# Other order of experts, powers, folds and statistics at both ends of a perceiver kernel

### Which function is being tuned?

```python
x = x + xattn(ctx_1024, layernorm(x))   # 16 heads of 64, softmax over 1601 + 64 keys
x = x + attn(layernorm(x))              # 16 heads, softmax(A1) - lam * softmax(A2), causal, RMS norm of each head
x = x + ffn(layernorm(x))

def ffn(x):                             # 8 experts, the 2 best of each row
    logits = x @ gate_w.T + gate_b
    logits = where(among_top_2(logits), logits, -inf)
    gate_score = softmax(logits)
    expert_out = einsum('bsd,edo->bseo', x, expert_w) + expert_b
    return einsum('bseo,bse->bso', expert_out, gate_score)
```

### What was edited?

- Tail, experts: VectorE's work of an odd tile is cut into `weigh_experts` and `close_experts` (the bias), and a new semaphore `ex_read` gives its banks back to TensorE ahead of the bias; tile 5 has the OA banks in place of tile 7; the second gating stands ahead of tile 3's weighing; TensorE and VectorE have another order of experts, biases and gate transposes; ScalarE turns the second gates ahead of scaling tile 6.
- Tail, GpSimd and ScalarE: the power for tile 0 stands ahead of the last batch's normalisation, the low part of its outputs ahead of the power for tile 1, the high part at the head of turn 2.
- Last slot: sums and statistics of the early tiles stand one to two units earlier, their normalisation one unit earlier.
- Start: value folds and their largest value stand ahead of the first maxima, the second batch's statistics behind the fourth maximum, GpSimd's and ScalarE's orders follow; output maps are spread otherwise over the maxima.
- Each batch's first scores wait for the two halves of the shift row one by one.

```diff
--- before.py
+++ after.py
@@ -412,15 +412,18 @@
-        def largest_of_all(pe, k):
-
+        def largest_turned(pe, k):
             pe.wait_ge(amax_rdy.sem, k + 1)
-            row, column = AMAX_OUT[k]
+            row, _ = AMAX_OUT[k]
             n = k + 1
...
             ins.then_inc(amax_row.sem, 1)
+
+        def largest_spread(pe, k):
+            _, column = AMAX_OUT[k]
+            n = k + 1
             pe.wait_ge(amax_one.sem, k + 1)
...
@@ -620,13 +625,12 @@
                 early_sums(dve, 0)
-                link(early_sums(dve, 1))
+                early_sums(dve, 1).then_inc(x1_read.sem, 1)
+                dve.wait_ge(x1_read.sem, 1)
+                for t in range(0, 3):
+                    nc.vector.bn_stats(st[:, t, :], xres[:, t, :])
             if u == X1_AT + 1:
-                nc.vector.bn_stats(st[:, 0, :], xres[:, 0, :]).then_inc(x1_read.sem, 1)
-                for t in range(1, 5):
-                    nc.vector.bn_stats(st[:, t, :], xres[:, t, :])
-            if u == X1_AT + 2:
-                for t in range(5, EARLY):
+                for t in range(3, EARLY):
                     ins = nc.vector.bn_stats(st[:, t, :], xres[:, t, :])
@@ -887,18 +891,22 @@
-            def weigh_experts(t, half):
-
-                if half == 0:
+            def weigh_experts(t, first, stop):
+                if first == 0:
                     dve.wait_ge(ex_mm.sem, t + 1)
-                for e in range(4 * half, 4 * half + 4):
+                for e in range(first, stop):
                     acc = xres[:, t, :] if e == 0 else xb[:, t, :]
...
                                                          lg[:, 7, t, e:e + 1], acc, ALU.mult, ALU.add)
-                    link(ins)
-                if half == 1:
-                    dve.wait_ge(ex_bias.sem, t + 1)
-                    nc.vector.tensor_tensor(xb[:, t, :], W[t % 2][:, 0:128], xb[:, t, :], ALU.add).then_inc(ex_odd.sem, 1)
+                    if e < NE - 1:
+                        link(ins)
+                    else:
+                        ins.then_inc(ex_read.sem, 1)
+                        dve.wait_ge(ex_read.sem, t // 2 + 1)
+
+            def close_experts(t):
+                dve.wait_ge(ex_bias.sem, t + 1)
+                nc.vector.tensor_tensor(xb[:, t, :], W[t % 2][:, 0:128], xb[:, t, :], ALU.add).then_inc(ex_odd.sem, 1)
@@ -935,23 +943,26 @@
             ln_normalise(dve, TB - 2).then_inc(ta["h2"].sem, 1)
-            weigh_experts(1, 0)
+            weigh_experts(1, 0, 4)
             side_reads(TB)
-            weigh_experts(1, 1)
+            weigh_experts(1, 4, 6)
             ln_normalise(dve, TB - 1).then_inc(ta["h2"].sem, 1)
+            weigh_experts(1, 6, NE)
             add_bias(0)
-            weigh_experts(3, 0)
+            close_experts(1)
             side_reads(SIDES)
...
             second1()
-            weigh_experts(3, 1)
             add_bias(2)
-            weigh_experts(5, 0)
-            weigh_experts(5, 1)
+            weigh_experts(3, 0, NE)
+            close_experts(3)
+            weigh_experts(5, 0, NE)
             add_bias(4)
-            weigh_experts(7, 0)
+            close_experts(5)
+            weigh_experts(7, 0, 4)
             add_bias(6)
-            weigh_experts(7, 1)
+            weigh_experts(7, 4, NE)
+            close_experts(7)
@@ -960,15 +971,14 @@
             denominators(pool, nc.gpsimd, LAST)
+            inverse_rms(Turn(0))
             normalise_outputs(pool, nc.gpsimd, LAST)
-            for n in range(TB):
+            outputs_low(pool, nc.gpsimd, LAST)
+            for n in range(1, TB):
                 inverse_rms(Turn(n))
-                if n > 0:
-                    ln_deviation(pool, n - 1)
+                ln_deviation(pool, n - 1)
                 if n == X1_SIDE:
                     ln_deviation(pool, TB)
-                if n == 1:
-                    outputs_low(pool, nc.gpsimd, LAST)
             ln_deviation(pool, TB - 1)
@@ -1054,6 +1064,11 @@
                     side_copies(m - 1)
+                if m == 2:
+                    for k in range(2):
+                        outputs_high(LAST, k)
+                if m == TB - 1:
+                    exp(t, 1)
                 if m - 1 == PJ_SIDE:
@@ -1066,11 +1081,8 @@
                 weights(t, 3)
-                if m + 1 < TB:
+                if m + 2 < TB:
                     exp(t.plus(1), 1)
-                if m == 1:
-                    for k in range(2):
-                        outputs_high(LAST, k)
             gate_exponentials(0)
@@ -1082,8 +1094,8 @@
             wait(act, "gates", Turn(1))
+            gate_columns(1)
             scale_experts(6)
-            gate_columns(1)
@@ -1102,13 +1114,13 @@
         def expert_banks(t):
-            if t == TB - 1:
+            if t == 5:
                 return [OA[:, k, :] for k in range(2)]
...
-            return ((0, 0, 0, 4), (1, 128, 4, 1)) if g == 0 else ((1, 128, 5, 3),)
+            return ((0, 0, 0, 4), (1, 128, 4, 1)) if g == 0 else ((0, 128, 5, 3),)
@@ -1195,12 +1207,12 @@
                     pe.wait_ge(ta["shifted"].sem, ta["shifted"].upto(Turn(TB - 1), t))
-                elif t == TB - 1:
+                elif t == 5:
                     wait(pe, "side1_out", side(SIDES))
...
                 else:
-                    pe.wait_ge(ex_odd.sem, t // 2)
+                    pe.wait_ge(ex_read.sem, 1 if t == 3 else 2)
                 for c in range(2):
@@ -1218,7 +1230,7 @@
                 if g == 1:
-                    pe.wait_ge(ex_odd.sem, 2)
+                    pe.wait_ge(ex_xb.sem, 2)
                 for bank, at, t, n in gate_places(g):
@@ -1268,24 +1280,25 @@
             side_products(TB)
+            experts(2)
             wait(pe, "gt", Turn(0))
...
             expert_bias(1)
-            experts(2)
             side_transposes(SIDES)
             side_products(SIDES)
+            experts(3)
             expert_bias(2)
-            experts(3)
             expert_bias(3)
             experts(4)
+            experts(5)
+            gate_transposes(1)
+            experts(6)
+            wait(pe, "gt", Turn(1))
             expert_bias(4)
-            experts(5)
-            experts(6)
+            expert_bias(5)
             experts(7)
-            gate_transposes(1)
-            wait(pe, "gt", Turn(1))
-            for t in range(5, TB):
-                expert_bias(t)
+            expert_bias(6)
+            expert_bias(7)
@@ -1469,7 +1482,7 @@
                                                ALU.mult, ALU.subtract).then_inc(g_rdy.sem, 1)
-            statistics_next(0, 6)
+            amax_values(0)
@@ -1560,9 +1573,9 @@
                         early_variances(dve, link, u)
-                    if b is LAST and u == H_AT - 2:
+                    if b is LAST and u == X1_AT + 2:
                         normalise_tiles(dve, range(0, 4))
-                    if b is LAST and u == H_AT - 1:
+                    if b is LAST and u == X1_AT + 3:
                         normalise_tiles(dve, range(4, EARLY)).then_inc(ta["h"].sem, 1)
@@ -1571,21 +1584,18 @@
             first_maxima(0)
-            statistics_next(6, TILES)
+            link(amax_values(1))
+            nc.vector.tensor_tensor(amax[:, 0:1], amax[:, 0:1], amax[:, 1:2], ALU.max).then_inc(amax_rdy.sem, 1)
             queries_low(Turn(0), 1)
             first_maxima(1)
-            amax_values(0)
+            largest_of_rows(dve, 1)
             first_maxima(2)
-            link(amax_values(1))
-            nc.vector.tensor_tensor(amax[:, 0:1], amax[:, 0:1], amax[:, 1:2], ALU.max).then_inc(amax_rdy.sem, 1)
+            wo_scale()
+            queries_low(Turn(0), 2)
             first_maxima(3)
-            largest_of_rows(dve, 1)
-            queries_low(Turn(0), 2)
-            wo_scale()
-            for n in range(4, 7):
-                first_maxima(n)
+            statistics_next(0, TILES)
             queries_low(Turn(0), 3)
-            for n in range(7, 2 * 8):
+            for n in range(4, 2 * 8):
                 first_maxima(n)
@@ -1709,8 +1719,6 @@
                   .then_inc(g_rdy_latents.sem, 1)
-            inverse_deviation_ctx(Turn(1))
-            pool.wait_ge(rstd_ctx.sem, rstd_ctx.upto(Turn(1)))
@@ -1726,16 +1734,24 @@
-            normalise_next(0, 6)
-            for g in range(WO_GROUPS):
-                if g == 2:
-                    normalise_next(6, TILES)
+            def output_map_low(g):
                 pool.wait_ge(wo_hi_done.sem, g + 1)
...
                   .then_inc(wo_lo_done.sem, 1)
+
             pool.wait_ge(lk_hi_done.sem, 1)
...
             pool.wait_ge(lk_done.sem, 1)
+            output_map_low(0)
+            inverse_deviation_ctx(Turn(1))
+            pool.wait_ge(rstd_ctx.sem, rstd_ctx.upto(Turn(1)))
+            output_map_low(1)
+            normalise_next(0, 6)
+            output_map_low(2)
+            output_map_low(3)
+            normalise_next(6, TILES)
```

(50 more changed lines are left out.)

### What did one profiled run look like?

One profiled execution on the slowest core, in us unless ns is written; L12 is line 12 of the kernel. 1 busy time (PEld: TensorE's weight loads), 2 busy tenths in 40 slices (PEclk: granted clock), 3 DMA queues, 4 the chain that ended last, 5 costly groups with the idle time before them and its releaser, 6 DMA issues.

```text
span 980.6 us, 20490 instructions
## 1 busy us (share of the span) xinstructions
PE 925.7 (94%) x8246; PEld 497.7 (51%) x8246; DVE 795.9 (81%) x1591; ACT 701.2 (72%) x1003; POOL 377.5 (38%) x376
## 2 busy tenths in 40 slices
PE   8679999999999999999999999999999998979985
PEld 5444445454545454545454545454545454557642
DVE  5969798989798989898979797979897845768945
ACT  4576778786878787878787787878787667545531
POOL 6562134433443435343434333434342304163342
PEclk9799999999999999999999999999999999979977
DMA  6212030302120303030212121121212000000000
GB/s 207 70 21 61 6 86 11 82 12 81 12 80 13 81 12 81 12 81 18 74 22 72 30 63 37 56 35 59 42 39 37 22 2 22 23 3 23 2 6 16
DMA packets 74565, 41.95 MB, mean 43 GB/s; under 512 B 62276, under 2 KB 69864, under 8 KB 74472
## 3 DMA queue, kind: packets, MB, share of 16 engines
q1 hardware_dynamic: 74184, 39.60, 16.2%
q10 hardware_dynamic: 288, 1.05, 0.3%
HBM read 25.98 MB, written 0.59 MB: 27 GB/s over the span
## 4 chain that ended last, share of the span: by engine, by line
PE 79%; DVE 12%; ACT 4%; issue 2%; POOL 1%; DMA 1%; POOLq 0%; ACTq 0%; DVEq 0%
PE S L2122 9%; PE S L2113 9%; PE OA L2146 9%; PE S L2116 8%; PE OA L2152 8%; PE OA L2149 8%; PE WW L2058 8%; PE WW L2085 1%; PE WW L2086 1%; PE WW L2087 1%; PE WW L2045 1%; PE S L1205 1%; DVE region L1517 1%; PE WW L2047 1%; PE WW L2046 1%
## 5 line engine op out<-in xcount | busy, mean ns | idle before, releaser
L1833 ACT ACTIVATE region<-S,sigma 128x1024 f16<-128x1024 f32 x208 | 231.6, 1113 | 142.2 <-PE S L2122 142.2
L1517 DVE TENSOR_TENSOR region<-S,region 128x1024 f16<-128x1024 f32 x208 | 252.4, 1214 | 47.7 <-ACT S L1837 47.6
L1505 DVE TENSOR_REDUCE mx<-WW 128x1 f32<-128x512 f32 (+1 forms) x480 | 262.6, 583 | 29.6 <-PE WW L2058 22.4
L1837 ACT ACTIVATE S<-S,sigma 128x1024 f32<-128x1024 f32 x208 | 224.3, 1078 | 0.0
L1652 POOL TENSOR_TENSOR xk<-raw,xk 128x508 f16<-128x508 f32 x64 | 63.3, 998 | 170.6 <-DVE xk L1384 170.6
L2058 PE MATMUL WW<-xT,region 128*128 128x512 f16 x360 | 124.8, 381 | 4.1 <-DVE region L1496 2.1
L2113 PE MATMUL S<-region,xT 128*128 128x512 f16 (+1 forms) x416 | 124.7, 381 | 3.4 <-DVE region L1517 1.7
L2122 PE MATMUL S<-region,xT 128*128 128x512 f16 (+1 forms) x416 | 124.2, 380 | 0.0
L2116 PE MATMUL S<-region,xT 128*128 128x512 f16 (+1 forms) x416 | 124.2, 380 | 0.0
L2146 PE MATMUL OA<-region,xk 128*128 128x512 f16 (+1 forms) x416 | 123.9, 379 | 0.0
L2149 PE MATMUL OA<-region,xk 128*128 128x512 f16 (+1 forms) x416 | 123.7, 379 | 0.0
(11 more groups left out here) (315 smaller groups left out, 1851.0 us busy)
## 6 DMA issues: line engine op xcount, KB each, us to landing
raw<-ctx SPq DMA_DIRECT2D x16, 768.0 KB
rb<-inv_dram SPq DMA_DIRECT2D x16, 512.0 KB, 3.5
xT<-xk SPq DMA_TRANSPOSE x48, 3.2
left_row<-left_pT SPq DMA_DIRECT2D x48, 2.0 KB
raw<-ctx SPq DMA_DIRECT2D x16, 32.5 KB
WO_lo<-L_xattn_Wq ACTq DMA_DIRECT2D x1, 512.0 KB, 3.8
WO_hi<-L_xattn_Wkv ACTq DMA_DIRECT2D x1, 512.0 KB, 4.7
lx<-x SPq DMA_DIRECT2D x1, 512.0 KB, 6.3
```

What stands on the lines that cost most here:

```text
L1505: nc.vector.tensor_reduce(mx[:, r, c:c + 1], W[BANK[("m", n)]][:, 0:width], AX.X, ALU.max)\
L1517: nc.vector.tensor_tensor(p_lo[k], src, p_hi[k], ALU.subtract).then_inc(lo_done.sem, 1)
L1833: nc.scalar.activation(p_hi[k], src, ACT.Exp, scale=sigma[:, 0:1])
L1837: nc.scalar.activation(src, src, ACT.Exp, scale=sigma[:, 0:1]).then_inc(e_done.sem, 1)
```

### What were the times without the change?

| | us |
|---|---|
| time, median of 3 runs (lowest to highest) | 978.41 (977.25 to 979.66) |
| the profiled execution's own time | 982.4 |
| span of the profiled execution | 980.6 |
| PE busy | 925.7 (94%) |
| DVE busy | 795.9 (81%) |
| ACT busy | 701.2 (72%) |
| POOL busy | 377.5 (38%) |

### Faster or slower?

Faster: a run takes 2.3% less time than it did.

| | before | after |
|---|---|---|
| median of the runs, us | 978.71 (977.25 to 979.66, 4 runs) | 957.01 (953.46 to 957.68, 4 runs) |
| ratio of the runs | | 0.9772, 95% interval 0.9745 to 0.9799 |
| span of the profiled execution, us | 980.6 | 955.3 |

What follows compares the result with a forecast made beforehand. The prediction took TensorE to bound the middle batches and engines waiting for each other to limit both ends: 978.4 - 8 (last tiles) - 1 (first tail tiles) - 1.5 (start) = about 968 us, 8 times in 10 between 962.5 and 973.5 us.

Steps and rivals of the forecast that it cites:

- the last slot: Slot before the tail: its earlier sums, statistics and normalisation had no term in the forecast's sum.
- the first tail tiles: Tail's first tiles: the power ahead saves up to 3 us, the next tile's power comes later; 1 us counted.
- the last tiles: Tail's end: gating fills VectorE's idle 8.94 us, banks are released without the add, TensorE hardly stops; 8 us counted.
- the shift row: Start of each middle batch: waiting for its halves separately removes no work, so nothing gained.
- The power ahead of the normalisation: First tail tiles, GpSimd: VectorE waits for the power behind the outputs' normalisation; moving it ahead saves up to 3 us.
- The low parts ahead of the next tile's power: First tail tiles: the next tile's power stands behind the outputs' low part, cutting up to 3 us to 1 us.
- two tiles at the higher clock: Last tiles, TensorE: two tiles' experts come at the higher clock, 2 x 1.5 us gained.
- the 5.16 us wait made the clock fall: Last tiles: TensorE's clock falls at its bias-product wait; experts take 1.98 us before it, 3.48 us at the lower clock.
- The middle batches: Batches between the two ends: TensorE is the limit, so the change gives nothing.
- The start: Kernel's beginning: earlier value folds can win at most 3.2 us; 1.5 us counted.
- the idle 3.2 us of VectorE: Start: VectorE is busy 16.81 of 20 us; in the rest maxima and output maps wait for each other.

### Why was the prediction wrong?

The direction was right and the size was not: about 968 us was forecast (962.5 to 973.5), 957.01 us was measured. The main cause of the measured gain is that waits at the end of the loop and in the tail went, and with some of them stretches at TensorE's lower clock: with the last slot alone changed the kernel took 973.0 us (6.3 less), with the first tail tiles alone 971.5 us (8.6 less), with the last tiles alone 973.7 us (6.5 less). A fourth part, the wait for the shift row cut in two, brought 2.6 us. The prediction found the last tiles, missed the last slot and the shift row, and missed most of the first tail tiles.

- **The last slot was given nothing. This step failed outright.** The move of sums, statistics and normalisation by one to two units had no term in the sum. TensorE waited there 2.73 us for the normalised tiles and 1.21 us for the statistics, and behind the longer wait 3.7 us of the trace had a granted clock of 0.56; together 5.9 us between the two traces. The table of busy time by stretch shows it in the trace of before, where TensorE was busy 59.88 of 60 us in the middle batches and 35.78 of 40 us here:

```profile
160.00:220.00 60.00, 59.88 (x625) 31.94 (x624) 50.08 (x97) 47.75 (x64) 22.11 (x20) 1.00 0.18 43
790.00:830.00 40.00, 35.78 (x275) 19.31 (x272) 21.91 (x40) 27.39 (x33) 10.90 (x7) 0.96 0.05 14
```

- **The power ahead of the normalisation was counted as at most 3 us, less 2 for the next tile's power behind the low parts. This term was mis-sized.** The 3 us are about the power's own length (2.9 us); what counted was how late the power came. Its input was ready at 857.10 and it started at 863.82, 6.7 us later: GpSimd first stood until 858.92 for the transfer of the inverse rows (8.84 us in all) and then spent 5.0 us on the normalisation. VectorE lost 6.15 us by it and TensorE 3.92 us, and the matmuls behind ran at a granted clock of 0.51, which had no term at all. The power alone brought 5.1 us by the runs and 6.15 us by the traces.
- **The low parts ahead of the next tile's power were to take back 2 us.** This term was too large: they held VectorE up by 0.64 us. Together with the moves that came with them (ScalarE's high parts behind the copy that TensorE waits for, and the late exponentials of tile 7) they brought 2.45 us more in the traces; behind ScalarE's copy a wait of TensorE of 2.14 us became 0.25, and eight matmuls took 1.16 us in place of 1.83.
- **The last tiles were given 8 us; alone the part brought 6.5. The size was about right, a reason was not.** The two profiled executions have 7.7 us here, but six executions of the old order took 33.3 to 36.3 us from tile 7's transposes to the last instruction of a compute engine, and the one of before is among the longest; the new order took 28.9 and 29.0 us, so it brought 4.4 to 7.4 us. That the forecast's 8 us stands so near to 7.7 is in part luck. The waits of 5.16 us (TensorE) and 8.94 us (VectorE) did shorten by the new order, which is the part that was right: TensorE's idle time from the transposes to the end fell from 13.5 to 6.9 us. But 3 us of the forecast were to come from two tiles at the higher clock, on the reading that the 5.16 us wait made the clock fall. The 3.48 us of tile 3 stand ahead of that wait (952.96 against 963.93), and tile 2 ahead of them took 3.78 us: the clock was at the lower level over tiles 2 and 3 already, came back for tile 4 (1.98 us) and was low again behind the wait. TensorE's time for the experts of tiles 2 to 7 is 17.3 us before (3.78 + 3.48 + 1.98 + 6.17 + 1.88) and 17.4 us after (3.78 + 3.76 + 3.78 + 2.15 + 1.98 + 1.98): nothing came from the clock. Tile 4, at the higher level before, is at the lower one after, and in four other executions of the old order tile 3 was at the higher level too. In its place came the very end, which the forecast had no term for: before, the gate transposes, their copy and the biases of tiles 5 to 7 stood behind the last experts, and VectorE ended 5.5 us behind these (972.5 to 978.0); after, it ended 3.6 us behind them (949.7 to 953.3).
- **The middle batches were given nothing, because TensorE is bound there.** It is, but "busy" does not say without gaps: at each batch's beginning TensorE stood 0.21 us until the second half of the shift row was copied, too little to stand in the list of waits, and again at every batch. With the two waits split and nothing else changed the kernel took 976.9 us against 979.8, a ratio of 0.9973 (0.9951 to 0.9995). The interval nearly reaches 1, but the traces are clear: from the first scores to the last slot the two kernels with split waits took 724.7 us each, six without them 726.9 to 727.9.
- **The start was given 1.5 us and brought none** (980.6 us against 979.8 alone, ratio 0.9990 to 1.0025). The step took the idle 3.2 us of VectorE for time to be won. The output maps did start 5 us earlier, but the statistics that they displaced became one block in which TensorE waited 3.90 us, and the maxima, which end last, ended where they had.

TensorE's clock here is what the profile's rows grant. The Trainium skill (TensorE: Matmul & The Clock Gate, "HAM oscillation — how this bites in real kernels") describes a loop in which each wait for a transfer lets the clock fall to half before the next piece of work. The trace agrees at two places, where TensorE waited for another engine: 0.56 behind the 2.9 us of standing in the last slot and 0.51 behind the 3.92 us in the first tail tiles.

How much of the last slot's 5.9 us is clock and how much is wait was read from the traces (3.9 us of waits, about 2 of clock) and not run by itself. Nor was it tried which of the three moves that came with the power (the low parts ahead of the next power, ScalarE's high parts behind the copy, the late exponentials of tile 7) brought the 2.45 us. The rows have 1.4 us of it up to tile 7's last subtraction of maxima, which points to ScalarE's high parts, and 1.1 us behind it, where the late exponentials act; but there TensorE also had a granted clock of 0.87 without these moves and 1.00 with them, so that cause stays open.

### What carries over to other kernels?

Price a moved instruction by when its input is ready, when it starts, and what its engine does in between: an engine that stands in order before a wait for a transfer looks occupied in the source and is idle in the trace. Look behind every wait of TensorE for work at the lower clock, and ahead of it too, for the clock may have been low already; in the last slot here this work was worth about half as much as the waits. A stage that is busy 99.8% may still have a short gap at each repetition, to be found from the distances between starts and not from the list of waits; and a term that is left at nothing should have been looked at in the table of busy time by stretch first. Where several kernels share a stretch unchanged, their traces tell how much that stretch varies by itself: here 1.0 us over some 700 us in one place and 3 us over 35 us in another.

### What did the runs show of the hardware?

A VectorE instruction on one column can take as long as a GpSimd instruction beside it: the 128x1 product in the start took 2.10 us from 41.33, beside GpSimd's subtraction of 2.12 us from 41.29, and 0.17 us before the change, where GpSimd ran scalings of 0.45 us each:

```profile
47.42 0.17 DVE L1478 TENSOR_TENSOR wscale<-wscale 128x1 f32<-128x1 f32 x1
```

The Trainium skill (SBUF — State Buffer, "Who interferes with whom") says that a VectorE instruction with two inputs in SBUF contends with a GpSimd instruction that reads SBUF; the row of 2.10 us agrees; the row of 0.17 us shows that not every such neighbour costs this much. The maxima from PSUM, with one input, kept their 1.2 us beside GpSimd's subtractions of 2.12 us. The long product delayed the output maps' scale by 1.9 us; the end of the start did not depend on it.
